# Halo rows on a quarter of the partitions per band, and features of 16 rows of 512

## The chip, the core and the metric

One core of a Trainium2 chip runs the kernel. The time is that of one launch on the device, in microseconds (us); the figure to be predicted is the median over runs of the changed kernel.

## The reference, cut to what matters

The input x has 8 images of 32 channels of 512 x 512 floats. Layer 0 normalises x over groups of two channels, blurs it with a separable 5 x 5 Gaussian (reflected at the borders) and adds the result to x. Layer 1 normalises again, quantises to 8 bits, and takes an "adder" convolution: minus the sum of |patch - w| over 32 input channels and 3 x 3 taps, for 32 output channels; that is scaled and added too.

```python
x = x + _L0_conv_ref(_gn(x))              # blur, 5 x 5
x = x + _L1_conv_ref(_gn(x), weight)      # -sum |q(x) - q(w)|, 3 x 3, 32 -> 32 channels
```

Since |a - w| = 2 max(a, w) - a - w, the second layer needs for each output channel, input channel and tap an elementwise maximum of the shifted image with a constant, and a sum over channels and taps, which a matmul does.

## The kernel before

**Layer 0** works on 128 groups of two channels. A channel's 512 rows are cut into 4 bands of 128 rows, one row to a partition, so that a group is 8 tiles of 128 x 512 floats (`rows_of`, four columns wider for the reflected border). The vertical part of the blur is a matmul over partitions. Rows of the bands above and below that reach into a band, its **halo**, don't lie in its partitions: they are copied by DMA into a tile `halo` (and, in the early stage, for the group's second channel into `halo_b`, which lies in a feature buffer), two rows above and two below, each once for every horizontal shift s from 0 to 4. That makes 20 partitions, with the 4 bands side by side in the columns. One matmul over 20 partitions with `halo_m` adds them.

`load_halo` (L350) issues these copies on SyncE's queue: ten DMAs per channel, each of 2 partitions x 3 bands x 512 floats (L353, L354).

**Layer 1** works on 64 chunks of 16 rows of each band. Partitions are 4 bands x 32 channels; `xt` holds 18 rows of 514 two-byte elements (bf16) per partition, the row with its border (QP = 514). A **feature** is one of 288 maxima per chunk, for an output channel and a tap (kh, kw): VectorE (L852, marked D in `PREP_MAKERS` and `LATE_MAKERS`) or ScalarE (L672, marked A, as Relu of x - w) reads 16 x 514 = 8224 elements in one run from row kh on (L852, L672), and writes them to one of 4 slots `feat_d` or 2 slots `feat_a`. The shift kw is taken by TensorE: `sum_feature` (L985) reads 512 columns of each row from column kw on, in 16 matmuls, four to each quarter of the output partitions. A chunk of the first 55 has 224 D and 64 A features, of the last 9 219 and 69.

**Order.** Three stages follow one another.
- *Early stage*: groups 0 to 17 of layer 0, while no features run. TensorE's order for a group (L956 on) is wide_pair 1, deviate_pair 0, wide_pair 2, deviate_pair 1, wide_pair 3, deviate_pair 2, wide_pair 0 of the next group, deviate_pair 3, with the matmuls of the group means (`group_mean`) between them. A `wide_pair` (L918) has, for each of two tiles, one matmul over 128 rows (L927) and one over the halo (L928); a `deviate_pair` (L930) has one for each tile (L934), which ends the tile (`tile_blurred`). wide_pair 0 and 2 wait for the halo of the first and second channel. Each float matmul shows as two records.
- SyncE's order in that stage (L427 on) is, for each group g: `halo_first` of g + 1, after deviate_pair 1 of g; the next load of x (`next_x`, L376); the store of the quantised group before (`store_q`, L381); `halo_second_apart` of g + 1, after deviate_pair 3 of g; and the store of g (`store_x1`, L372).
- *Steady stage*: 55 chunks, each beside two groups of layer 0 whose pieces stand at steps of the feature order (`BLUR_STEPS`, L327; `blur_piece`, L892). Here a tile takes five matmuls and one halo matmul (L912). SyncE's order (L450 on) is by unit of 36 features: store a unit, load the next residual; `halo_second` of a group stands before the second unit's store and waits until the group's tile 3 is blurred, `halo_first` of the next stands before the fourth's. The halo of the second channel is needed by tile 4's halo matmul.
- *Late stage*: the last 9 chunks, features alone.

`widen` (L776) and `clip_q` (L769) are VectorE's share of layer 0.

Of the kernel before, what the change touches and what calls it, by code (L numbers as in the profile page):

```python
# [72 lines left out]
X1_PARTS = len(X1_TILES)  # L73
PAIRS = TILES // 2


# [44 lines left out]
def shape_constants():  # L121
# [29 lines left out]
    halo_m = np.zeros((P, P))  # L151
    halo_m[:20] = halo.reshape(20, P)
    ident = np.eye(P)
# [45 lines left out]
def build(nc, x, weight, consts, out):  # L199
# [12 lines left out]
    with ctx:  # L212
# [3 lines left out]
        def sem(name):  # L216
            return ctx.enter_context(nc.semaphore(name))

        xt = sb("xt", [P, 2 * XT], BF16)
        feat_d = sb("feat_d", [P, D_SLOTS, FEAT], BF16)  # L220
        feat_a = sb("feat_a", [P, A_SLOTS, FEAT], BF16)
        res = sb("res", [P, 2, UNIT_COLS], F32)
# [7 lines left out]
        xin = sb("xin", [P, 2, TILES, XP], F32)  # L230
        halo = sb("halo", [20, BANDS, W], F32)
        q_int = sb("q_int", [P, TILES, XP], I16)
# [15 lines left out]
        blur_m = kept[:, 0:9 * P].rearrange("p (s k m) -> p s k m", s=3, k=3)  # L248
        halo_m = kept[0:20, 9 * P:10 * P]
        ident = kept[:, 10 * P:11 * P]  # L250
# [23 lines left out]
        pair_sum = rows_in(feat_d[:, 3, :])  # L274
        halo_b = feat_a[0:20, 0, :].bitcast(F32)[:, 0:BANDS * W].rearrange("p (t w) -> p t w", t=BANDS)

# [34 lines left out]
        passed = sem("passed")  # L311
        setup_v, setup_t, neg_ready = sem("setup_v"), sem("setup_t"), sem("neg_ready")

        block = ctx.enter_context(nc.Block())
# [30 lines left out]
        def _(sync):  # L345
# [4 lines left out]
            def load_halo(p, ch, to):  # L350
                t = ch * BANDS
                for s in range(5):
                    sync.dma_start(to[2 * s:2 * s + 2, 1:4, :], rows_of[p][P - 2:P, t:t + 3, s:s + W]).then_inc(halo_loaded[ch], 16)  # L353
                    sync.dma_start(to[10 + 2 * s:12 + 2 * s, 0:3, :], rows_of[p][0:2, t + 1:t + 4, s:s + W]).then_inc(halo_loaded[ch], 16)  # L354

# [126 lines left out]
            sync.wait_ge(x_loaded, 16 * (N_GROUPS + 2 - AHEAD))  # L482
            sync.wait_ge(halo_loaded[0], 160 * N_GROUPS + 160)

# [55 lines left out]
        def _(act):  # L540
# [119 lines left out]
            def iteration(k, prep, first):  # L660
# [4 lines left out]
                for i, who in enumerate(pattern.order):  # L665
# [3 lines left out]
                    if who == "A":  # L669
                        slot, used = pattern.a_table[a]  # L670
                        wait_counted(act, feat_a_free, made + (used + A_SLOTS))
                        nc.scalar.activation(feat_a[:, slot, :], xt[:, bass.ds(source + (tap // 3) * QP, FEAT)], ACT.Relu,  # L672
                                             bias=neg_qw[:, (u * FU + f) * TAPS + tap:(u * FU + f) * TAPS + tap + 1]).then_inc(feat_a_ready, 1)
                        a += 1
# [26 lines left out]
        def _(dve):  # L701
            nc.vector.memset(halo[:, :, :], 0.0)
            nc.vector.memset(halo_b, 0.0)
# [136 lines left out]
            def iteration(k, prep):  # L840
# [4 lines left out]
                for i, who in enumerate(pattern.order):  # L845
                    u, at = i // PER_UNIT, i % PER_UNIT
                    tap, f = at // FU, at % FU
                    half, step = i // HALF, i % HALF
                    if who == "D":
                        slot, used = pattern.d_table[d]  # L850
                        dve.wait_ge(feat_d_free, made + (used + D_SLOTS))  # L851
                        nc.vector.tensor_scalar(feat_d[:, slot, :], xt[:, bass.ds(source + (tap // 3) * QP, FEAT)],  # L852
                                                qw[:, (u * FU + f) * TAPS + tap:(u * FU + f) * TAPS + tap + 1], None, ALU.max).then_inc(feat_d_ready, 1)
                        d += 1
                    if prep:
                        prep_step(2 * k + half + AHEAD, half, step)
# [10 lines left out]
        def _(pe):  # L867
# [24 lines left out]
            def blur_piece(g, p, n, after_s=None):  # L892
# [16 lines left out]
                else:  # L909
                    if band == 0:  # L910
                        pe.wait_ge(halo_loaded[i // BANDS], 160 * g + 160)
                    nc.tensor.matmul(dst, halo_m, halo[:, band, :], start=False, stop=True).then_inc(tile_blurred, 1)  # L912

# [4 lines left out]
            def wide_pair(g, p, n):  # L918

                q = PAIRS * g + n  # L920
                if n % 2 == 0:
                    pe.wait_ge(wide_ready, 2 * g + n // 2 + 1)
                    pe.wait_ge(halo_loaded[n // 2], 160 * g + 160)
                if q >= 3:
                    pe.wait_ge(x1_ready, 2 * (q - 2))
                for i, kind, dst in early_tiles(g, n):
                    nc.tensor.matmul(dst, blur_m[:, 2, kind, :], wide[p % 2][:, i, :], start=True, stop=False)  # L927
                    nc.tensor.matmul(dst, halo_m, (halo_b if n // 2 else halo)[:, i % BANDS, :], start=False, stop=False)  # L928

# [55 lines left out]
            def sum_feature(u, tap, f, slot, feat, free):  # L985
                kw = tap % 3
                for s in range(SETS):
                    for r in range(RPB):
                        for j in range(QUAD):
                            at = ((SETS * j + s) * RPB + r) * QP + kw  # L990
                            ins = nc.tensor.matmul(sums[32 * j:32 * j + 32, u % 2, r * W:(r + 1) * W], sel[:, s * (FU + 1) + f, :], feat[:, slot, at:at + W],  # L991
# [85 lines left out]
```

## Time and profile before

| | us |
|---|---|
| median of 3 runs | 33721.99 (33687.02 to 33763.88) |
| the profiled execution | 33743.52 |
| its span in the profile | 33741.7 |
| VectorE busy | 33076.8 |
| ScalarE busy | 32565.7 |
| TensorE (matmuls) busy | 27322.9 |
| VectorE's features, 14291 | 32527.3 |
| ScalarE's features, 4141 | 29365.1 |

PE is TensorE, PEld its weight loads, DVE is VectorE, ACT ScalarE, SPq the queue of DMAs that SyncE issues. Busy times may overlap between engines; a share of the span is an average over stages, so that each stage is to be read by itself. In a timeline row "x2" is the number of records that were merged, and a bracket gives the idle time before it and what ended it; "issue" is time in which the engine waited for nothing that the profile shows. PEclk is TensorE's granted clock, 1.00 for 2.4 GHz and 0.50 for 1.2 GHz.

### The profile page before, as it was taken

The numbers are of one execution on the slowest core, as the hardware profiler recorded it, in microseconds if no ns is written. First come the engines' busy times: TensorE is split into PE (matmuls) and PEld (weight loads), VectorE is DVE, ScalarE is ACT, GpSimd is POOL, SyncE is SP. The second block draws the span as 40 slices with busy tenths as digits, with TensorE's granted clock in tenths as the row PEclk, the third lists the DMA queues.
The fourth block names the chain that finished last, engine by engine and source line by source line (L and its number), as shares of the span: only waits on it lengthen the run. The fifth ranks groups of instructions, "written<-read, shape, count | busy, mean of one in ns | idle before, by whom it ended". The sixth has DMA issues, their size and how long they took to land.

```text
span 33741.7 us, 745266 instructions
## 1 busy us (share of the span) xinstructions
PE 27322.9 (81%) x319724; PEld 9858.5 (29%) x320300; DVE 33076.8 (98%) x15360; ACT 32565.7 (97%) x7918; POOL 3035.5 (9%) x1161
## 2 busy tenths in 40 slices
PE   8888888888888888888888888888888888766666
PEld 2222222222222222222322222223222222222222
DVE  5999999999999999999999999999999999999999
ACT  5999999999999999999999999999999999999999
POOL 2110000101000011011000000100010001000000
PEclk8999999999999999999999999999999999999899
DMA  4111111111111111111111111111111111111110
GB/s 134 40 45 47 40 43 44 45 43 40 49 43 41 43 46 43 42 40 49 43 40 43 46 43 43 40 49 43 40 45 44 43 43 40 43 23 22 23 25 17
DMA packets 706863, 1447.61 MB, mean 43 GB/s; under 512 B 152852, under 2 KB 284436, under 8 KB 695376
## 3 DMA queue, kind: packets, MB, share of 16 engines
q1 hardware_dynamic: 703568, 1398.62, 16.4%
q8 instruction: 2685, 43.99, 0.6%
q14 instruction: 610, 5.00, 0.1%
HBM read 694.31 MB, written 672.14 MB: 40 GB/s over the span
## 4 chain that ended last, share of the span: by engine, by line
DVE 43%; issue 39%; PE 10%; ACT 6%; POOL 2%; DVEq 0%; ACTq 0%; DMA 0%; SPq 0%; POOLq 0%; PEld 0%
DVE feat_d L852 42%; ACT feat_a L672 6%; PE sums L991 6%; PE blurred L908 2%; POOL coef L498 1%; POOL spread L498 1%; PE blurred L912 1%; PE sums L927 0%; PE sums L928 0%; ACT res L609 0%; PE sums L934 0%; DVE q_int L771 0%; DVEq L851 0%; PE sums L1002 0%; PE blurred L927 0%
## 5 line engine op out<-in xcount | busy, mean ns | idle before, releaser
L852 DVE TENSOR_SCALAR feat_d<-xt,qw 128x8224 bf16 x14291 | 32527.3, 2354 | 244.6 <-PE sums L991 239.9
L672 ACT ACTIVATE feat_a<-xt,neg_qw 128x8224 bf16 (+1 forms) x4141 | 29365.1, 7155 | 701.4 <-PE sums L991 690.4
L991 PE MATMUL sums<-feat_d,sel 128*32 128x512 bf16 x228656 | 15600.7, 402 | 3842.0 <-DVE feat_d L852 3735.0
L991 PEld LDWEIGHTS sums<-feat_d,sel 128*32 128x32 bf16 x228656 | 5479.6, 100 | 14610.6 <-DVE feat_d L852 8574.3
L991 PE MATMUL sums<-feat_a,sel 128*32 128x512 bf16 x66256 | 4804.7, 414 | 1971.5 <-ACT feat_a L672 1967.5
L908 PE MATMUL blurred<-xin,kept 128*128 128x512 f32 x7040 | 3952.1, 643 | 0.0
L991 PEld LDWEIGHTS sums<-feat_a,sel 128*32 128x32 bf16 x66256 | 1658.2, 102 | 5002.2 <-ACT feat_a L672 2653.7
L498 POOL TENSOR_TENSOR spread<-x_stats,moment 128x1 f32<-128x1 f32 x257 | 779.1, 3031 | 24431.5 <-DVE moment L754 19893.4
L908 PEld LDWEIGHTS blurred<-xin,kept 128*128 128x128 f32 x7040 | 1062.3, 188 | 1523.4 <-issue 1486.9
L498 POOL TENSOR_TENSOR coef<-moment,neg_half 128x1 f32<-128x1 f32 x257 | 1259.6, 4901 | 1626.0 <-DVE moment L756 841.3
L912 PE MATMUL blurred<-halo,kept 20*128 20x512 f32 x1760 | 1022.4, 661 | 0.0
L908 PE MATMUL blurred<-xin,centre 128*128 128x512 f32 x1760 | 990.4, 645 | 0.0
L1002 PE MATMUL sums<-res,kept 128*128 128x512 f32 x2048 | 973.3, 598 | 0.0
L550 ACT ACTIVATE xin<-blurred,coef 128x512 f32<-128x512 f32 (+1 forms) x660 | 602.6, 913 | 77.3 <-PE blurred L912 77.3
L941 PE MATMUL blurred<-xt,sel 128*32 128x512 bf16 x9216 | 631.4, 395 | 0.9 <-DMA xt<-q_scratch 0.9
L609 ACT ACTIVATE res<-sums,bias 128x1024 f32<-128x1024 f32 x512 | 564.6, 1103 | 4.1 <-PE sums L1002 4.0
L498 POOL TENSOR_TENSOR coef<-moment,coef 128x1 f32<-128x1 f32 x386 | 558.3, 1446 | 68.9 <-POOL coef L498 68.7
L1002 PEld LDWEIGHTS sums<-res,kept 128*128 128x128 f32 x2048 | 394.5, 193 | 326.0 <-issue 253.1
L604 ACT ACTIVATE q_int<-xin,coef 128x4096 int16<-128x4096 f32 x120 | 457.0, 3809 | 12.5 <-POOL coef L498 12.5
L498 POOL TENSOR_TENSOR spread<-spread 128x1 f32<-128x1 f32 x257 | 438.5, 1706 | 46.1 <-POOL spread L498 46.1
L597 ACT ACTIVATE q_int<-xin,x_stats 128x4096 bf16<-128x4096 f32 x110 | 410.3, 3730 | 3.6
L584 ACT ACTIVATE q_int<-xin,x_stats 128x4096 bf16<-128x4096 f32 x110 | 409.4, 3722 | 1.8
(115 smaller groups left out, 4252.0 us busy)
## 6 DMA issues: line engine op xcount, KB each, us to landing
res<-x_scratch SPq DMA_DIRECT2D x4096, 64.0 KB, 2.1
out<-res SPq DMA_DIRECT2D x4096, 64.0 KB, 1.9
xin<-x SPq DMA_DIRECT2D x122, 2048.0 KB, 9.4
x_scratch<-xin SPq DMA_DIRECT2D x120, 2048.0 KB, 7.5
xt<-q_scratch SPq DMA_DIRECT2D x256, 578.2 KB, 9.4
q_scratch<-q_int SPq DMA_DIRECT2D x256, 514.0 KB, 8.9
halo<-xin SPq DMA_DIRECT2D x2310, 12.0 KB
xt<-x SPq DMA_DIRECT2D x8, 2048.0 KB, 9.4
```

Of the source, the lines that this page charges most:

```text
L498: return lambda: nc.gpsimd.tensor_tensor(o, a, b, op)
L550: nc.scalar.activation(rows_of[p][:, first:end, 2:2 + W], blurred[:, bank:bank + end - first, :], ACT.Identity, bias=coef1[:, p % 2, 1:2], ...
L597: nc.scalar.activation(junk(g), rows_of[p][:, :, 2:2 + W], ACT.Square, bias=x1_stats[:, 0:1], accum_out=x1_stats[:, 1:2]).then_inc(x1_seen, 1)
L604: nc.scalar.activation(q_int[:, :, 2:2 + W], rows_of[p][:, :, 2:2 + W], ACT.Identity, bias=coef2[:, 1:2], scale=coef2[:, 0:1]).then_inc(q_ ...
L609: nc.scalar.activation(res[:, u % 2, :], sums[:, u % 2, :], ACT.Identity, bias=bias[:, int(late), u:u + 1]).then_inc(sums_free, 1)
L672: nc.scalar.activation(feat_a[:, slot, :], xt[:, bass.ds(source + (tap // 3) * QP, FEAT)], ACT.Relu, bias=neg_qw[:, (u * FU + f) * TAPS + ...
L852: nc.vector.tensor_scalar(feat_d[:, slot, :], xt[:, bass.ds(source + (tap // 3) * QP, FEAT)], qw[:, (u * FU + f) * TAPS + tap:(u * FU + f) ...
L908: nc.tensor.matmul(dst, m, rows_of[p][:, i, s:s + W], start=(s == 0), stop=False)
L912: nc.tensor.matmul(dst, halo_m, halo[:, band, :], start=False, stop=True).then_inc(tile_blurred, 1)
L941: ins = nc.tensor.matmul(blurred[32 * j:32 * j + 32, r, :], sel[:, s * (FU + 1) + FU, :], xt[:, at:at + W], start=(tap == 0 and s == 0), s ...
L991: ins = nc.tensor.matmul(sums[32 * j:32 * j + 32, u % 2, r * W:(r + 1) * W], sel[:, s * (FU + 1) + f, :], feat[:, slot, at:at + W], start= ...
L1002: ins = nc.tensor.matmul(sums[:, u % 2, r * W:(r + 1) * W], ident, res[:, u % 2, r * W:(r + 1) * W], start=False, stop=True)
```

## The change

The halo of band b gets partitions 32 b to 32 b + 19 of its own, all bands in the same 512 columns. `halo_m` is repeated at these partitions, and a halo matmul reads its operands there. `load_halo` now issues one DMA per band border, shift and side: thirty per channel, each of 2 partitions x 512 floats. In `wide_pair` the two halo matmuls follow each other, behind the two others, on different quarters of the partitions. A feature has 16 rows of 512 elements: VectorE and ScalarE read from column kw on of each of 16 rows of 514, and write densely; TensorE reads at multiples of 512.

```diff
@@ -72,6 +72,7 @@
 PAIRS = TILES // 2
+HALO_LOADED = 16 * 2 * 5 * (BANDS - 1)
@@ -149,7 +150,8 @@
-    halo_m[:20] = halo.reshape(20, P)
+    for band in range(BANDS):
+        halo_m[32 * band:32 * band + 20] = halo.reshape(20, P)
@@ -217,8 +219,8 @@
-        feat_d = sb("feat_d", [P, D_SLOTS, FEAT], BF16)
-        feat_a = sb("feat_a", [P, A_SLOTS, FEAT], BF16)
+        feat_d = sb("feat_d", [P, D_SLOTS, ROWS * W], BF16)
+        feat_a = sb("feat_a", [P, A_SLOTS, ROWS * W], BF16)
-        halo = sb("halo", [20, BANDS, W], F32)
+        halo = sb("halo", [P, W], F32)
-        halo_m = kept[0:20, 9 * P:10 * P]
+        halo_m = kept[:, 9 * P:10 * P]
-        halo_b = feat_a[0:20, 0, :].bitcast(F32)[:, 0:BANDS * W].rearrange("p (t w) -> p t w", t=BANDS)
+        halo_b = feat_a[:, 0, :].bitcast(F32)[:, 0:W]
@@ -310,6 +312,14 @@
+        def taken(source, tap):
+            kh, kw = tap // 3, tap % 3
+            return xt[:, bass.ds(source + kh * QP, FEAT)].rearrange("p (r c) -> p r c", c=QP)[:, :, kw:kw + W]
+
+        def feature(feat, slot):
+            return feat[:, slot, :].rearrange("p (r c) -> p r c", c=W)
@@ -350,8 +360,10 @@
             def load_halo(p, ch, to):
                 t = ch * BANDS
                 for s in range(5):
-                    sync.dma_start(to[2 * s:2 * s + 2, 1:4, :], rows_of[p][P - 2:P, t:t + 3, s:s + W]).then_inc(halo_loaded[ch], 16)
-                    sync.dma_start(to[10 + 2 * s:12 + 2 * s, 0:3, :], rows_of[p][0:2, t + 1:t + 4, s:s + W]).then_inc(halo_loaded[ch], 16)
+                    for band in range(BANDS - 1):
+                        above, below = 32 * band + 32 + 2 * s, 32 * band + 10 + 2 * s
+                        sync.dma_start(to[above:above + 2, :], rows_of[p][P - 2:P, t + band, s:s + W]).then_inc(halo_loaded[ch], 16)
+                        sync.dma_start(to[below:below + 2, :], rows_of[p][0:2, t + band + 1, s:s + W]).then_inc(halo_loaded[ch], 16)
@@ -669,7 +681,7 @@
-                        nc.scalar.activation(feat_a[:, slot, :], xt[:, bass.ds(source + (tap // 3) * QP, FEAT)], ACT.Relu,
+                        nc.scalar.activation(feature(feat_a, slot), taken(source, tap), ACT.Relu,
@@ -849,7 +861,7 @@
-                        nc.vector.tensor_scalar(feat_d[:, slot, :], xt[:, bass.ds(source + (tap // 3) * QP, FEAT)],
+                        nc.vector.tensor_scalar(feature(feat_d, slot), taken(source, tap),
@@ -908,8 +920,9 @@
                     if band == 0:
-                        pe.wait_ge(halo_loaded[i // BANDS], 160 * g + 160)
-                    nc.tensor.matmul(dst, halo_m, halo[:, band, :], start=False, stop=True).then_inc(tile_blurred, 1)
+                        pe.wait_ge(halo_loaded[i // BANDS], HALO_LOADED * (g + 1))
+                    at = slice(32 * band, 32 * band + 20)
+                    nc.tensor.matmul(dst, halo_m[at, :], halo[at, :], start=False, stop=True).then_inc(tile_blurred, 1)
@@ -920,12 +933,14 @@
                 for i, kind, dst in early_tiles(g, n):
                     nc.tensor.matmul(dst, blur_m[:, 2, kind, :], wide[p % 2][:, i, :], start=True, stop=False)
-                    nc.tensor.matmul(dst, halo_m, (halo_b if n // 2 else halo)[:, i % BANDS, :], start=False, stop=False)
+                for i, kind, dst in early_tiles(g, n):
+                    at = slice(32 * (i % BANDS), 32 * (i % BANDS) + 20)
+                    nc.tensor.matmul(dst, halo_m[at, :], (halo_b if n // 2 else halo)[at, :], start=False, stop=False)
@@ -983,11 +998,10 @@
             def sum_feature(u, tap, f, slot, feat, free):
-                kw = tap % 3
-                            at = ((SETS * j + s) * RPB + r) * QP + kw
+                            at = ((SETS * j + s) * RPB + r) * W
```

The final wait on SyncE and the memset of `halo` follow the new shape and count.

## Rows read from the trace of the kernel before

**Rows 1.** Busy time by stage: us, PE, PEld, DVE, ACT, POOL (instructions), PEclk, DMA share, GB/s

```profile
44.00:692.00 648.00, 570.70 (x1066) 197.12 (x1066) 344.36 (x258) 356.60 (x359) 178.68 (x156) 0.82 0.40 134
...
20000.00:21000.00 1000.00, 827.92 (x9661) 295.31 (x9676) 990.74 (x462) 972.61 (x241) 90.23 (x36) 0.96 0.17 44
```

**Rows 2.** Waits, whole span: us in total, times, longest us

```profile
ACT feat_a L672 <- PE sums L991: 690.4, 412, 9.6
...
DVE feat_d L852 <- PE sums L991: 239.9, 200, 5.1
```

**Rows 3.** Groups by line and shape: busy us, mean ns, idle before

```profile
L852 DVE TENSOR_SCALAR feat_d<-xt,qw 128x8224 bf16 x14291 | 32527.3, 2354 | 244.6 <-PE sums L991 239.9 <-PEq L982 2.8
L672 ACT ACTIVATE feat_a<-xt,neg_qw 128x8224 bf16 x4072 | 28877.7, 7155 | 696.9 <-PE sums L991 690.4 <-PEq L983 4.2
...
L771 DVE TENSOR_SCALAR q_int<-q_int 128x4096 bf16<-128x4096 int16 x128 | 156.0, 1219 | 15.2 <-ACT q_int L604 15.2
...
L735 DVE TENSOR_SCALAR qw<-qw,small 128x288 f32<-128x288 f32 x1 | 0.4, 370 | 0.0
...
L736 DVE TENSOR_SCALAR qw<-qw 128x288 f32<-128x288 f32 x1 | 0.3, 310 | 0.0
```

**Rows 4.** SyncE's queue, early stage, in order of time: start us, us

```profile
300.01 0.38 SPq L348 DMA_DIRECT2D xin<-x  x1
...
308.38 1.90 SPq L354 DMA_DIRECT2D feat_a<-xt  x1
...
312.39 0.64 SPq L354 DMA_DIRECT2D feat_a<-xt  x1
...
326.50 0.66 SPq L353 DMA_DIRECT2D halo<-xin  x1
...
332.53 0.62 SPq L354 DMA_DIRECT2D halo<-xin  x1
```

**Rows 5.** TensorE, early stage, in order of time: start us, us, idle before

```profile
61.48 1.91 PE L927 MATMUL blurred<-feat_d,kept 128*128 128x512 f32 x2
...
66.55 1.98 PE L934 MATMUL sums<-xin,centre 128*128 128x512 f32 x4
...
314.63 2.04 PE L927 MATMUL sums<-feat_d,kept 128*128 128x512 f32 x2 [6.00 <-issue]
...
322.61 3.78 PE L934 MATMUL blurred<-xt,centre 128*128 128x512 f32 x4
...
327.65 1.12 PE L928 MATMUL sums<-feat_a,kept 20*128 20x512 f32 x2
328.70 1.12 PE L927 MATMUL sums<-feat_d,kept 128*128 128x512 f32 x2
...
340.89 0.59 PE L889 MATMUL scal<-spread,kept 128*128 128x1 f32 x2
...
681.77 1.98 PE L934 MATMUL sums<-xin,centre 128*128 128x512 f32 x4
```

**Rows 6.** The window view after that gap, columns as in rows 1

```profile
314.60:326.20 11.60, 11.57 (x13) 3.52 (x14) 3.58 (x2) 2.78 (x2) 0.00 (x0) 0.50 0.46 165
326.60:333.00 6.40, 6.40 (x16) 2.08 (x15) 4.13 (x5) 1.19 (x2) 3.98 (x3) 1.00 0.07 15
```

**Rows 7.** TensorE, one group of the steady stage: start us, us, idle before

```profile
20250.31 1.12 PE L912 MATMUL blurred<-halo,kept 20*128 20x512 f32 x2
...
20272.61 1.12 PE L912 MATMUL blurred<-halo,kept 20*128 20x512 f32 x2
...
20275.29 1.06 PE L991 MATMUL sums<-feat_d,sel 128*32 128x512 bf16 x16 [0.58 <-DVE feat_d L852]
```

**Rows 8.** SyncE's queue, the same stretch

```profile
20251.52 0.71 SPq L353 DMA_DIRECT2D halo<-xin  x1
...
20257.64 0.62 SPq L354 DMA_DIRECT2D halo<-xin  x1
```

**Rows 9.** SyncE's queue at the start

```profile
30.42 0.87 SPq L353 DMA_DIRECT2D halo<-xin  x1
```

More of the change, by code:

```diff
@@ L482, in _ @@
             sync.wait_ge(x_loaded, 16 * (N_GROUPS + 2 - AHEAD))
-            sync.wait_ge(halo_loaded[0], 160 * N_GROUPS + 160)
+            sync.wait_ge(halo_loaded[0], HALO_LOADED * (N_GROUPS + 1))
         @block.gpsimd
@@ L701, in _ @@
         def _(dve):
-            nc.vector.memset(halo[:, :, :], 0.0)
+            nc.vector.memset(halo[:, :], 0.0)
             nc.vector.memset(halo_b, 0.0)
@@ L922, in wide_pair @@
                     pe.wait_ge(wide_ready, 2 * g + n // 2 + 1)
-                    pe.wait_ge(halo_loaded[n // 2], 160 * g + 160)
+                    pe.wait_ge(halo_loaded[n // 2], HALO_LOADED * (g + 1))
                 if q >= 3:
```

## The prediction

> **What bounds the kernel now.** First the windows by stage [rows 1]. There are two regimes. Between 20000 and 21000 us VectorE is busy 990.74 of 1000 us, ScalarE 972.61 and TensorE 827.92: VectorE sets the pace, and the two waits that it or ScalarE has on TensorE are small over the whole span, 239.9 and 690.4 us [rows 2]. In the early stage, 44 to 692 us, no features run; TensorE is busiest with 570.70 of 648 us, VectorE and ScalarE are little over half busy. So the edit to the features is to be priced on VectorE's instruction, and the edit to the halo on the early stage's loop.
>
> Then the lines by shape [rows 3]. A feature on VectorE takes 2354 ns for 8224 elements, on ScalarE 7155 ns. What an element costs can be read off its neighbours. Two instructions on 288 floats differ only in that one reads its scalar from a tile, as the feature does: 370 against 310 ns, so the pointer costs 60 ns. The clip, without one, takes 1219 ns for 4096 two-byte elements in 8 rows of 512. (2354 - 60 - 1219) / (8224 - 4096) = 0.2604 ns per element, and 152 ns are fixed.
>
> Then SyncE's queue and TensorE in the early stage [rows 4, 5]. A halo transfer on 2 partitions occupies the queue for 0.62 us and the next starts 0.67 us after it (nine steps from 326.50 to 332.53), so that ten end at 333.15; a load of x on 128 partitions takes 0.38. The queue's second half of a group ended its last issue at 313.03, and TensorE, idle for 6.00 us, starts the pair that needs it at 314.63: some 1.57 us to land. So **the issue of halo transfers already lies on the early stage's path**. Last TensorE's clock [rows 6]: in the 11.6 us after that gap 0.50 was granted (the lower level), from 326.6 on 1.00; four float matmuls (two records each) start in the 7.98 us from 314.63 to 322.61, so one takes 2.0 us at the one level, and 1.05 (327.65 to 328.70) at the other [rows 5].
>
> **The change part by part.**
>
> *Features of 16 x 512.* 32 of 8224 elements go. VectorE: 32 x 0.2604 = 8.3 ns; the tables of makers give it 55 x 224 + 9 x 219 = 14291 features, so 14291 x 8.3 = **119 us**. ScalarE: at most 7155 / 8224 = 0.87 ns per element, 28 ns x 4141 = 115 us; both engines shrink alike, and neither becomes the bound. I take 119 us off. What could spoil it is the read. The clip starts its rows 4 bytes past a multiple of 8 and pays nothing, and a feature with kh = 1 starts 1028 bytes on; but no VectorE instruction of the trace starts at an odd two-byte element, as every feature with kw = 1 will, in all 16 rows: 55 x 74 + 9 x 73 = 4727 of them. Bounds: nothing, or half the rate, 8192 x 0.2604 = +2133 ns each, 10.08 ms in all. A gain beyond 8.3 ns has no place, since the rate is already the full one. The nearest rows (clip, kh = 1) say nothing; I take that, and make the other end a rival. More rows per instruction: 8 rows cost the clip nothing visible (152 ns fixed; 160 in one row of 288 floats, if each of these costs twice 0.26), so 16 get nothing; had they 8 ns, the gain would be gone and the total 119 us higher.
>
> The Trainium skill contradicts itself here. "Advanced Engine Details and Errata", section 2x-1p Requirements, asks for a start address that is 4-byte aligned, and 4x takes over that condition, which speaks against this change. "Vector Engine (DVE) Microarchitecture Reference", section 5.1, says that 4-byte alignment makes no difference. By the first the sum below would be the half-rate rival's, by the second it stands; no run here shows it yet.
>
> *TensorE's features* read columns at a multiple of 512 instead of kw further: the 16 matmuls take 1.06 us and TensorE waits for VectorE ahead of them [rows 7], so nothing that they gain or lose is on the path: zero; without that cover, a gain, which nothing excludes, would stay inside the 239.9 us that VectorE waits for TensorE at all.
>
> *The halo transfers.* Ten per half of a group become thirty, of 2 partitions x 1 row instead of 2 x 3. Their price is not in the trace. Lower bound: the 0.38 us of the x load, with the 0.05 us between issues 0.43; or, if the 0.67 went by rows, a third, 0.22. Upper: up to 1.90 us, which single issues took beside a load of x [rows 4]. The nearest row is the present halo issue, equal in partitions and queue; bytes don't set it, since 2 MB take 0.38. I take 0.67, so a half takes 29 x 0.67 + 0.62 = 20.05 us instead of 6.65.
>
> *Early stage, per group.* SyncE's first half for the next group (halo_first) waits for the second deviate pair; wide_pair 0 needs it. The second half (halo_second_apart) waits for the fourth deviate pair, behind wide_pair 0; wide_pair 2 needs it, and the second deviate pair follows. So the loop is: 0.11 us to wake (322.61 + 3.78 to 326.50) + 20.05 + 1.57 = 21.73, then wide pair, means and deviate pair, then 21.73 again, then wide pair and deviate pair. The other TensorE work lies under the transfers, as do the store and load of x that SyncE issues between the halves (0.4 us each). Halo matmuls that run two at a time leave three float matmuls to a wide pair: 6.0 us at the low clock, and 3.6 to 3.8 for a deviate pair, some 0.9 for the means (0.59 and a second pair overlapping it); at the high clock 3.15, 1.8 and 0.45. Together 20.1 or 10.35. TensorE will idle some 15 us ahead of each; after 6.00 us of idling it got 11.6 us at 0.50 [rows 5, 6], which covers either piece. So the low clock: 43.5 + 20.1 = **63.6 us a group**. Now it is (681.77 - 66.55) / 17 = 36.2. 17 x 27.4 = 466 us.
>
> *Start.* The first half's issue begins at 30.42 [rows 9]; sixty issues take 2 x 20.05 and some 1 us that the first three now lose, so that the second half has landed at 73.1 (30.42 + 41.1 + 1.57), and wide_pair 2 of group 0, now at 61.48 [rows 5], starts 12 us later. VectorE and ScalarE are not the bound: under 360 us of 648 [rows 1].
>
> *Two halo matmuls in a row* alone would take 2 to 4 us off a group; that is in the 20.1. If they don't overlap: 17 x 2 x 2.0 = +68 us.
>
> *Steady stage.* halo_second starts as soon as tile 3 of a group is blurred: at 20251.52 in one group, its last of ten issued at 20257.64 + 0.62 [rows 8]. The halo matmul that needs it, of tile 4, runs at 20272.61 [rows 7], 21.1 us after the first issue. Thirty would have landed after 20.05 + 1.57 = 21.6: 0.5 us late, in 110 halves. Behind it wait TensorE's features; VectorE has four slots, 9.4 us, and TensorE waits for it (0.58 us in the row). So zero; without that cover 110 x 0.5 = 55 us. halo_first has until the next half, and the unit stores behind both on the queue wait for ScalarE anyway.
>
> **Sum**, against the profiled execution's 33743.5: + 466 + 12 - 119 = 34102.5. The median shown lies 21.5 lower, so **34080 us** (rounded), 1.1% slower. What a measurement of this kernel can tell from no change is about 0.2%, 67 us.
>
> **The rivals.**
>
> *Half rate at odd elements.* VectorE takes two elements per cycle on 4727 features: 34080 + 10083 = 44160 us; a smaller penalty gives something between. For it: the unaligned read is new. Against it: 4 bytes past a multiple of 8 cost the clip nothing. Chance 0.13. The Trainium skill's 2x-1p Requirements, named above, would bring this about.
>
> *Cheap issues, no change.* At 0.43 us a half takes 12.9 us, and if TensorE keeps its high clock a group takes 2 x (12.9 + 1.68) + 10.35 = 39.5: 33743.5 + 56 + 5 - 119 - 21.5 = 33664. For it: 0.38 for far more data. Against: those use all partitions; with the low clock a group takes 49.3 and the total is 33830. Chance 0.07.
>
> *Faster.* If the issue goes by rows, 0.22 us each, thirty take the time of ten, the loop only loses the overlapped halo matmuls (18 x 2.1 = 38 us), and 33743.5 - 38 - 119 - 21.5 = 33565. The point from which it decides: early growth equals 119 us at 42.5 us a group, that is at 0.32 us per issue with the low clock, 0.48 with the high one. No 2-partition issue of rows 4 is under 0.62. Chance 0.05.
>
> *The change doesn't do what it says*: the halo matmuls don't overlap, 34080 + 68 = 34148, inside my case.
>
> **Numbers.** My case 0.75: from 33914 (high clock, 17 x 9.75 = 166 less) to 34290 (no overlap 68, contended issues at 2.6 us a group 44, steady waits 55 and a little more). The range goes down to 33660 to take in cheap issues at either clock; it leaves out the half rate (0.13) and the faster case (0.05). Faster 0.05, same 0.07, slower 0.88.
>
> **What would show it.** Right: feature rows of 2346 and 7128 ns with all kw alike; the early stage ending near 1170 us instead of 692, SyncE's queue nearly full of halo issues of 0.62 us in it, TensorE at 0.50. Wrong: two groups of VectorE durations by kw, or issues under 0.45 us, or an early stage that ends before 810 us.

## The result, and the profile after

The changed kernel takes **33919.83 us** in the median of five runs (33904.15 to 33959.36), the kernel before, on the same chip, 33738.5 us: ratio 1.0059, 95% interval 1.0046 to 1.0072. It is slower, as forecast, and inside the range, but by 0.6% and not by 1.1%. The profiled execution took 33959.36 us, the slowest of the five; its span is 33957.6 us.

Where the time went is seen in one row. The first feature of VectorE, which ended the early stage of the kernel before at 723.7 us, starts 352 us later. The timelines of VectorE before and after (start us, us; the first row is merged from 67 features, the second from 2):

```profile
723.73 152.26 DVE L852 TENSOR_SCALAR feat_d<-xt,qw 128x8224 bf16 x67 [2.76 <-PEq L982]
```

```profile
1076.22 4.62 DVE L864 TENSOR_SCALAR feat_d<-xt,qw 128x8192 bf16 x2 [1.85 <-PEq L997]
```

From there to the end the kernel before had 33741.7 - 723.7 = 33018.0 us, the changed one 33957.6 - 1076.2 = 32881.4: some 137 us come back in these two executions. The windows by stage of the changed kernel (columns as in [rows 1], to which they answer; the early stage now reaches to 1060):

```profile
44.00:1060.00 1016.00, 465.06 (x1068) 175.24 (x1068) 344.29 (x257) 363.50 (x368) 178.30 (x156) 0.71 0.26 89
20000.00:21000.00 1000.00, 827.10 (x9714) 295.87 (x9730) 992.46 (x463) 973.17 (x245) 89.70 (x36) 0.95 0.18 45
```

In the early stage VectorE, ScalarE and POOL do as much as before (344 and 364 us busy, against 344 and 357), only spread over 1016 us; TensorE does less, 465 us against 571. No engine bounds it by itself. What sets it is a loop through SyncE's queue and TensorE: the thirty transfers of a half are issued, the last one lands, and TensorE works off the piece that waited for them. The queue, in order of time, answers to [rows 4]:

```profile
306.46 0.59 SPq L365 DMA_DIRECT2D halo<-xin  x1
307.10 0.56 SPq L366 DMA_DIRECT2D halo<-xin  x1
...
324.05 0.56 SPq L366 DMA_DIRECT2D halo<-xin  x1
324.80 0.39 SPq L358 DMA_DIRECT2D xt<-x  x1
...
334.05 0.86 SPq L365 DMA_DIRECT2D feat_a<-xin  x1
334.96 1.21 SPq L366 DMA_DIRECT2D feat_a<-xin  x1
...
352.57 0.56 SPq L366 DMA_DIRECT2D feat_a<-xin  x1
...
360.95 0.62 SPq L365 DMA_DIRECT2D halo<-xt  x1
...
379.51 0.58 SPq L366 DMA_DIRECT2D halo<-xt  x1
```

The queue issues without a pause from 306.46 to 324.61, thirty transfers of 0.56 us, 0.605 apart. Not every half is as quick: the next begins with 0.86 and 1.21 us (334.05, 334.96), the one after it has 0.63 from start to start. Over the 34 halves of the stage, one takes 18.1 to 20.1 us, 18.94 in the mean, from its first issue to the end of its last; TensorE starts 1.20 us behind that (352.57 + 0.56 to 354.33; the median of the 34). TensorE meanwhile (answers to [rows 5]):

```profile
75.03 1.99 PE L949 MATMUL sums<-xin,centre 128*128 128x512 f32 x4
...
354.33 3.55 PE L940 MATMUL sums<-feat_d,kept 128*128 128x512 f32 x4 [15.00 <-issue]
357.81 1.13 PE L943 MATMUL sums<-feat_a,kept 20*128 20x512 f32 x4
358.86 1.99 PE L949 MATMUL sums<-xin,centre 128*128 128x512 f32 x4
360.69 0.28 PE L901 MATMUL scal<-spread,kept 128*128 128x1 f32 x2
...
361.05 1.96 PE L940 MATMUL blurred<-feat_d,kept 128*128 128x512 f32 x4
362.94 1.13 PE L943 MATMUL blurred<-feat_a,kept 20*128 20x512 f32 x4
...
381.28 3.72 PE L940 MATMUL sums<-feat_d,kept 128*128 128x512 f32 x4 [15.08 <-issue]
...
388.26 1.88 PE L940 MATMUL sums<-feat_d,kept 128*128 128x512 f32 x4
...
1034.69 1.98 PE L949 MATMUL sums<-xin,centre 128*128 128x512 f32 x4
```

Three things are to be seen. TensorE idles some 15 us ahead of each piece that needs a halo. "x4" on the halo rows is two matmuls of two records each, in 1.05 us (357.81 to 358.86), while the two wide ones take 1.89 at the high clock (361.05 to 362.94): the halo matmuls do run two at a time. And the wide matmuls behind the wait take 3.5 to 3.7 us, twice as long, but what follows is at full speed already. So it is behind 25 of the 36 waits of TensorE of more than 4 us in this stage (counted in the trace); behind the other 11 the halo pair still takes its 2.08 us. The window view says the same by the granted clock:

```profile
338.95:354.30 15.35, 0.38 (x2) 0.30 (x3) 9.23 (x5) 8.55 (x6) 4.22 (x2) 0.55 0.03 10
354.33:357.90 3.57, 3.57 (x6) 1.24 (x6) 0.00 (x0) 0.00 (x0) 0.00 (x0) 0.55 1.02 371
357.90:366.20 8.30, 8.30 (x26) 3.28 (x26) 4.14 (x5) 1.30 (x2) 4.00 (x3) 1.00 0.26 90
```

The loop, from the deviate pair at 75.03 to the one at 1034.69, takes (1034.69 - 75.03) / 17 = 56.5 us a group. It was 36.2. Issue and landing of two halves, 2 x (18.94 + 1.20), are 40.3 of the 56.5.

The groups by shape, which answer to [rows 3], and VectorE's waits for TensorE, to [rows 2]:

```profile
L864 DVE TENSOR_SCALAR feat_d<-xt,qw 128x8192 bf16 x14291 | 32441.4, 2348 | 190.7 <-PE sums L1005 187.0 <-PEq L997 1.9
L684 ACT ACTIVATE feat_a<-xt,neg_qw 128x8192 bf16 x4072 | 28737.5, 7121 | 653.7 <-PE sums L1005 649.1 <-PEq L998 3.3
```

```profile
DVE feat_d L864 <- PE sums L1005: 187.0, 158, 5.1
```

### The profile page after: what moved, and what is told of

It reads as the page before. It is cut to its first block, busy times and chain, and to the rows that moved or that the text cites. A ratio compares the mean times of both kernels' runs of the same rounds, so it can differ in the third digit from the quotient of the medians.

```text
span 33957.6 us, 751168 instructions
## 1 busy us (share of the span) xinstructions
PE 26972.4 (79%) x319724; PEld 9739.4 (29%) x320300; DVE 32988.3 (97%) x15360; ACT 32422.0 (95%) x7918; POOL 3017.3 (9%) x1161
## 4 chain that ended last, share of the span: by engine, by line
DVE 44%; issue 37%; PE 10%; ACT 6%; POOL 2%; DVEq 0%; SPq 0%; ACTq 0%; DMA 0%; POOLq 0%; PEld 0%
DVE feat_d L864 43%; PE sums L1005 6%; ACT feat_a L684 5%; PE blurred L920 2%; POOL coef L510 1%; POOL spread L510 1%; PE blurred L925 1%; PE sums L940 0%; DVEq L863 0%; DVE q_int L783 0%; DVE feat_d L813 0%; ACT res L621 0%; PE blurred L940 0%; PE sums L949 0%; PE sums L943 0%
## 5 line engine op out<-in xcount | busy, mean ns | idle before, releaser
L864 DVE TENSOR_SCALAR feat_d<-xt,qw 128x8192 bf16 x14291 | 32441.4, 2348 | 190.7 <-PE sums L1005 187.0
L684 ACT ACTIVATE feat_a<-xt,neg_qw 128x8192 bf16 (+1 forms) x4141 | 29222.8, 7121 | 658.2 <-PE sums L1005 649.1
L1005 PEld LDWEIGHTS sums<-feat_d,sel 128*32 128x32 bf16 x228656 | 5400.4, 100 | 14882.4 <-DVE feat_d L864 8981.9
L1005 PE MATMUL sums<-feat_a,sel 128*32 128x512 bf16 x66256 | 4683.7, 407 | 1752.6 <-ACT feat_a L684 1750.4
L940 PE MATMUL sums<-feat_d,kept 128*128 128x512 f32 x192 | 135.8, 846 | 351.5 <-issue 341.6
L609 ACT ACTIVATE q_int<-xin,x_stats 128x4096 bf16<-128x4096 f32 x110 | 410.4, 3731 | 3.6
```

What stands on the lines that cost most here:

```text
L609: nc.scalar.activation(junk(g), rows_of[p][:, :, 2:2 + W], ACT.Square, bias=x1_stats[:, 0:1], accum_out=x1_stats[:, 1:2]).then_inc(x1_seen, 1)
L684: nc.scalar.activation(feature(feat_a, slot), taken(source, tap), ACT.Relu, bias=neg_qw[:, (u * FU + f) * TAPS + tap:(u * FU + f) * TAPS + ...
L864: nc.vector.tensor_scalar(feature(feat_d, slot), taken(source, tap), qw[:, (u * FU + f) * TAPS + tap:(u * FU + f) * TAPS + tap + 1], None, ...
```

## The experiments

The medians of the kernel before differ between sessions (33738, 33692, 33630 and 33642 us), so each run is compared by its ratio to the kernel before on its own chip.

| run | median us | ratio (95%) | first feature at us |
|---|---|---|---|
| kernel before | 33738.5 | 1 | 723.7 |
| changed kernel | 33919.8 | 1.0059 (1.0046 to 1.0072) | 1076.2 |
| features alone | 33562.1 | 0.9966 (0.9952 to 0.9979) | 717.2 |
| halo alone | 34034.7 | 1.0105 (1.0090 to 1.0121) | 1071.3 |
| thirty transfers, unpaired | 34068.5 | 1.0113 (1.0097 to 1.0128) | 1206.4 |
| pairs, ten transfers | 33530.6 | 0.9952 (0.9939 to 0.9966) | 662.7 |
| all kw = 0 | 33414.7 | 0.9941 (0.9926 to 0.9956) | 723.9 |
| all kw = 1 | 33573.1 | 0.9985 (0.9976 to 0.9995) | 722.7 |
| twelve transfers | 33477.8 | 0.9959 (0.9945 to 0.9972) | 732.1 |
| thirty, reordered | 33900.6 | 1.0080 (1.0064 to 1.0095) | 1138.2 |
| features, reordered | 33525.8 | 0.9964 (0.9951 to 0.9978) | 701.6 |
| features alone, again | 33529.3 | 0.9963 (0.9949 to 0.9976) | 715.2 |
| twelve transfers, again | 33557.1 | 0.9974 (0.9964 to 0.9985) | 731.0 |

### The two parts by themselves

Features alone: the kernel before with these edits of the change.

```diff
-        feat_d = sb("feat_d", [P, D_SLOTS, FEAT], BF16)
+        feat_d = sb("feat_d", [P, D_SLOTS, ROWS * W], BF16)
...
+                        nc.vector.tensor_scalar(feature(feat_d, slot), taken(source, tap),
...
+                            at = ((SETS * j + s) * RPB + r) * W
```

`feat_a` and ScalarE's read change in the same way.

> The kernel before with the features of 16 rows of 512 alone; the halo as before. My theory: the change's loss is all in the early stage (the first feature starts 352 us later than before) and its gain (some 137 us behind that) comes from the features. Then the first feature starts within 10 us of where it did before (723.7 us), and the total is 110 to 150 us less than before, some 33600 us, ratio 0.996. Rival: only VectorE's shorter instruction counts (14291 x 6 ns = 86 us) and the other 50 us of the gain come from the halo matmuls that sit on other quarters: 70 to 95 us less.

Halo alone: the same edits undone in the changed kernel.

> The changed kernel with the features of before (8224 elements): only the halo part. My theory: all of the loss and none of the gain, + 340 to 360 us, some 34090 us; early stage ends as in the changed kernel, the mean of a VectorE feature is 2354 ns again, VectorE's waits for TensorE are near 245 us again. Rival, as above: some 50 us of the steady gain stay, + 290 to 310 us.

Features alone: 33562.1 against 33691.6, 130 us less, and the early stage ends where it did; in a second run on another chip it was 33529.3 against 33642.2, 113 less. Halo alone: 343 us more, the early stage ends at 1071 us, 348 us later than in the kernel before (1071.3 - 723.7). The parts add up within their uncertainty (-0.34% and +1.05% against +0.59%, each uncertain by 0.13 to 0.16%, some 50 us).

That uncertainty is as large as the 50 us that the rival gives to the halo's new place, so these totals don't exclude it. Two later runs on one chip do: behind the first feature, the profiled executions with the new halo place (twelve transfers, again) and with the features alone (again) take 33544.6 - 731.0 = 32813.6 and 33527.5 - 715.2 = 32812.3 us.

Of the 130 us, 86 are VectorE's instruction (below). The other 40 or so go with waits, and are not explained: VectorE waited for TensorE 240 us in the kernel before, 168 with the features alone, 187 in the changed kernel, and 199 with the old features and the new halo. But the same kernel with twelve transfers waited 114 us in one execution and 155 in the other, so a difference of 40 us in this row is no evidence of a cause.

### The number of transfers and the pairs

Thirty transfers, unpaired: features as changed, the halo layout and matmuls of before, its transfers cut by band.

```diff
-                    sync.dma_start(to[2 * s:2 * s + 2, 1:4, :], rows_of[p][P - 2:P, t:t + 3, s:s + W]).then_inc(halo_loaded[ch], 16)
+                    for band in range(BANDS - 1):
+                        sync.dma_start(to[2 * s:2 * s + 2, band + 1, :], rows_of[p][P - 2:P, t + band, s:s + W]).then_inc(halo_loaded[ch], 16)
...
```

The rows below a band are cut in the same way.

> Features of 16 x 512 and the halo layout of before (20 partitions, 4 bands side by side, one halo matmul after each wide one), but its ten transfers per channel are cut into thirty of one band each. It parts the number of transfers from the pairing of the matmuls. My theory: the issue sets the early loop, 2 x (30 x 0.605 + 1.7) + 2 x 4.2 + 0.45 + 2 x 1.8 with the high clock = 52 to 58 us a group against 54.4 in the changed kernel: the first feature starts 2 to 5 us a group later than there, 1090 to 1160 us, the total is 20 to 90 us above the changed kernel. Rival: the new layout itself (operands on other quarters, 60 more partitions) costs the time, and cutting the transfers alone leaves the early stage near 720 to 800 us.

Pairs, ten transfers: the changed kernel without two thirds of its transfers (it leaves out the halo of two borders of three, and waits for the smaller count).

```diff
-                    for band in range(BANDS - 1):
+                    for band in range(1):
```

> The changed kernel with the transfers of the first band border alone, ten per channel instead of thirty; the halo of two borders of three is left out of the blur. It keeps the pairs of halo matmuls and takes back the number of transfers. My theory: the loop is 2 x (10 x 0.605 + 1.7) + 10.35 = 26 us, or what VectorE and ScalarE need if that is more, against 36.2 before; the early stage ends 60 to 180 us before that of the kernel before, first feature at 540 to 660 us, total 200 to 320 us below the kernel before. Rival: the pairs change nothing on the path; first feature near 720 us.

Cutting the transfers, on the old layout, puts the first feature at 1206 us, 489 us later than the features alone: so the number of issues, not the layout, costs the time. That first feature is 46 us later than I had allowed, and the total is 0.54% above the changed kernel's ratio, some 180 us, where 20 to 90 were expected. The pairs are worth 130 us there (1206.4 - 1076.2), 7.7 us a group instead of 2 to 5. With ten transfers the pairs bring 54 us against the features alone (717.2 - 662.7), and both expectations were missed: the first feature was to start by 660 us, and the total is 161 us (0.48%) below the kernel before and not 200 to 320. Against the features alone, on the same chip, only 32 of the 54 us show in the total (33562.1 - 33530.6). The loop of 26 us that was expected did not come: the groups are some 34 us apart. TensorE in the run with thirty unpaired transfers shows why the pairs were worth more than a matmul's time:

```profile
450.38 2.05 PE L936 MATMUL blurred<-feat_d,kept 128*128 128x512 f32 x2 [13.40 <-issue]
452.36 2.07 PE L937 MATMUL blurred<-feat_a,kept 20*128 20x512 f32 x2
...
458.36 3.78 PE L943 MATMUL sums<-xt,centre 128*128 128x512 f32 x4
...
462.41 1.10 PE L936 MATMUL sums<-feat_d,kept 128*128 128x512 f32 x2
```

```profile
450.38:461.90 11.52, 11.52 (x12) 3.48 (x13) 0.00 (x0) 0.00 (x0) 0.00 (x0) 0.50 0.49 177
462.00:468.00 6.00, 6.00 (x18) 2.46 (x17) 3.34 (x5) 1.30 (x2) 3.19 (x3) 0.99 0.02 7
```

Here both halo matmuls behind the wait take 2.07 us at all of 35 waits of more than 4 us: the low clock lasts 11.5 us at this one, over the whole piece on the path, against mostly 3.6 us in the changed kernel.

### What brings the clock back

Two things differ between these: the order (wide, halo, wide, halo against wide, wide, halo, halo), and that the halo matmuls run two at a time. One run parts them: thirty transfers on the old layout, the matmuls of a pair reordered.

```diff
                 for i, kind, dst in early_tiles(g, n):
                     nc.tensor.matmul(dst, blur_m[:, 2, kind, :], wide[p % 2][:, i, :], start=True, stop=False)
+                for i, kind, dst in early_tiles(g, n):
                     nc.tensor.matmul(dst, halo_m, (halo_b if n // 2 else halo)[:, i % BANDS, :], start=False, stop=False)
```

> The run with thirty transfers on the old layout, but each pair's two wide matmuls first and its two halo matmuls behind them, on the same 20 partitions, so that they don't run at once. It parts the order of the matmuls from their running two at a time. In the run with the old order TensorE had some 12 us of the low clock after each wait, in the changed kernel mostly 3.7. Theory A: the order (two matmuls over 128 rows next to each other) brings the clock back; then the low stretch is under 6 us, and the first feature starts at 1095 to 1130 us. Theory B: running two at a time brings it back; then it stays at some 12 us, and the first feature starts at 1190 to 1215 us as with the old order (1206).

The first feature starts at 1138 us: 68 us earlier than in the old order, 62 later than with the halo matmuls two at a time, and outside both theories' figures (8 us above theory A's, 52 below theory B's). At 19 of 36 waits the clock is back after 3.7 us with the halo matmuls one after the other (two in 1.91 us, 433.47 to 435.38), against none of 35 in the old order, so the order alone can do that:

```profile
429.82 3.72 PE L936 MATMUL blurred<-feat_d,kept 128*128 128x512 f32 x4 [14.06 <-issue]
433.47 1.98 PE L938 MATMUL blurred<-feat_a,kept 20*128 20x512 f32 x4
435.38 1.98 PE L944 MATMUL sums<-xt,centre 128*128 128x512 f32 x4
```

```profile
429.80:433.47 3.67, 3.65 (x4) 1.16 (x4) 0.00 (x0) 0.00 (x0) 0.00 (x0) 0.51 1.03 373
433.47:442.00 8.53, 8.53 (x24) 3.73 (x24) 2.57 (x5) 1.29 (x2) 2.62 (x2) 1.00 0.24 84
...
395.90:409.60 13.70, 11.73 (x17) 4.71 (x18) 2.12 (x4) 0.00 (x0) 1.74 (x3) 0.50 0.51 179
```

It doesn't at the other 17: from 395.9 to 409.6 us the same run has 0.50 granted throughout. So theory A holds for part of the waits, and about half of the pairs' worth (62 of 130 us) is their running two at a time, be it by the matmul's time or by the clock (25 of 36).

With ten transfers the same reordering is a cheap edit.

> Features of 16 x 512, the halo of before (ten transfers, 20 partitions), and in each early pair the two wide matmuls first, then the two halo matmuls one after the other. If the order brings TensorE's high clock back sooner, as the run with thirty transfers and this order showed against the one without, then the mean granted clock between 100 and 650 us rises above 0.81 and the first feature starts 15 to 60 us before that of the features alone (717 us): 655 to 700 us, and the total is lower by as much. Rival: where the waits of TensorE are only some 6 us, as here, the order changes nothing; first feature 710 to 725 us, total the same as the features alone.

> The features alone once more, to stand beside the two others on one chip: 0.3 to 0.4% below the kernel before, first feature near 717 us.

On one chip, the mean granted clock between 100 and 650 us is 0.84 with the new order and 0.81 without, and the first feature starts at 701.6 and 715.2 us. The 14 us are a little less than the 15 to 60 expected, and the totals (33525.8 and 33529.3) don't tell them apart. They are more than the same kernel differs by from one execution to the next (717.2 and 715.2 us with the features alone, 732.1 and 731.0 with twelve transfers). But the rival is right on the waits that it speaks of: in the window below, the halo matmuls stay slow behind all 8 waits of more than 4 us with the new order, and behind all 4 with the old. What the new order gains lies behind the waits of 1 to 4 us: none of the float matmuls there is slow at 14 of 22, against 8 of 21. The two windows, new order first:

```profile
100.00:650.00 550.00, 451.62 (x926) 177.48 (x924) 302.96 (x229) 317.30 (x318) 164.18 (x138) 0.84 0.44 148
```

```profile
100.00:650.00 550.00, 482.16 (x919) 168.46 (x917) 305.64 (x230) 314.11 (x320) 166.76 (x139) 0.81 0.43 147
```

### Reads at an odd element

> Features of 16 x 512 with the halo of before (as the run with the features alone), but every feature reads from column 0 of its rows: the shift kw is left out. My theory: a read that starts at an odd two-byte element keeps the rate and costs one cycle more per row and port, 8.3 ns per feature; then the mean of a VectorE feature falls from 2346 to 2343 ns and the total by some 40 us against the features alone. Rival: the 16 rows themselves or other work cost what is missing of the 8.3 ns; then the mean and the total stay.

```diff
-            kh, kw = tap // 3, tap % 3
+            kh, kw = tap // 3, 0
```

This is against the features alone; the second run has 1 in place of 0.

> The same with every feature read from column 1, an odd element. My theory: mean 2353 to 2354 ns, that is 8 ns more than with column 0 for all 14291, and the total 70 to 130 us above the run with column 0. Rival of the prediction (half the rate at odd elements): mean near 4480 ns and some 30 ms more.

The groups of VectorE's features, of the run with the features alone, with all kw = 0, and with all kw = 1 (busy us, mean ns):

```profile
L860 DVE TENSOR_SCALAR feat_d<-xt,qw 128x8192 bf16 x14291 | 32442.0, 2346 | 173.4 <-PE sums L998 167.6 <-PEq L990 3.5
```

```profile
L860 DVE TENSOR_SCALAR feat_d<-xt,qw 128x8192 bf16 x14291 | 32402.8, 2347 | 87.7 <-PE sums L998 77.5 <-PEq L990 2.7
```

```profile
L860 DVE TENSOR_SCALAR feat_d<-xt,qw 128x8192 bf16 x14291 | 32527.4, 2355 | 138.6 <-PE sums L998 134.7 <-PEq L990 2.7
```

The mean of one was to fall from 2346 to 2343 ns and did not: it moves by some ns from run to run of the same instruction (2348 in the changed kernel, 2346 with the features alone, 2350 with twelve transfers), while the total busy time of these three stays within 1.1 us (32441.4, 32442.0 and 32442.5). Read by that: all kw = 1 against all kw = 0 is 124.6 us, 8.7 ns for each of 14291; a third of them at kw = 1 costs 39.2 us, 8.3 ns for each of 4727. All kw = 1 is where the kernel before was, 32527.3.

The trace of the changed kernel alone says the same, and parts the odd start from any shift. From start to start of two features without a wait between them it has 2262.7 ns in the mean for kw = 0, 2262.9 for kw = 2, which starts at an even element, and 2271.2 for kw = 1; the kernel before has 2271.2 to 2271.3 for all three. So the rate is kept, and **a read of 16 rows that starts at an odd element costs as much as the 32 elements saved**. Whether it is paid by the row was not tried: every feature has 16.

In totals all kw = 0 is 0.22 to 0.25% below the features alone (75 to 85 us, on another chip and uncertain by some 70), where 40 were expected. The two runs on one chip differ by 158 us, more than the 70 to 130 expected; the 34 us beyond the 124.6 go with waits for TensorE, 77.5 and 134.7 us, the row that differed by 41 us between two executions of one kernel. The prediction's rival, half the rate, would have been near 4480 ns. The Trainium skill ("Vector Engine (DVE) Microarchitecture Reference", section 5.1) says that 4-byte alignment makes no difference to the mode; these runs agree, with 8.3 to 8.7 ns per instruction beside it.

### Fewer transfers for the same rows

If the number of issues sets the early loop, the same halo in fewer transfers should take the loss back. On its quarter a band's halo rows are put in the order side, row, shift; one transfer then reads a row five times, shifted by one column each time, onto 5 partitions: 12 transfers per channel.

```diff
-                for s in range(5):
+                for r in range(2):
                     for band in range(BANDS - 1):
-                        above, below = 32 * band + 32 + 2 * s, 32 * band + 10 + 2 * s
-                        sync.dma_start(to[above:above + 2, :], rows_of[p][P - 2:P, t + band, s:s + W]).then_inc(halo_loaded[ch], 16)
+                        above, below = 32 * band + 32 + 5 * r, 32 * band + 10 + 5 * r
+                        sync.dma_start(to[above:above + 5, :], shifted(rows_of[p][P - 2 + r:P - 1 + r, t + band, 0:W])).then_inc(halo_loaded[ch], 16)
...
+                return bass.AP(rows.tensor, rows.offset, [list(rows.ap[0]), [1, 5], *[list(d) for d in rows.ap[1:]]])
```

> The changed kernel with the halo rows in another order on their quarter (side, row, shift instead of side, shift, row), so that one transfer takes a row with all five shifts onto 5 partitions: 12 transfers per channel instead of 30, nothing left out. My theory: the number of issues sets the early loop; at 0.56 to 0.62 us each twelve take 7.3 us, the first feature starts at 650 to 690 us, and the total is 33500 to 33560 us, below the features alone by up to 60 us and below the kernel before by 0.4 to 0.6%. Rival: an issue's price goes by partitions or bytes (5 rows of 2 KB instead of 2), the early stage ends later than 724 us, and the total is above that of the features alone.

> The run with twelve transfers of 5 partitions once more, on the same chip as the features alone. Its first feature started at 732 us, 15 us later than theirs, since its issue costs 0.71 us instead of 0.61. My theory: the steady stage is the same, so it is 5 to 25 us slower than the features alone, which five rounds may not tell from none. Rival: the halo matmuls on other quarters help the steady stage, and it is 20 us or more faster.

SyncE's queue with twelve transfers:

```profile
428.64 0.72 SPq L368 DMA_DIRECT2D halo<-xt  x1
429.41 0.68 SPq L369 DMA_DIRECT2D halo<-xt  x1
...
436.52 0.67 SPq L369 DMA_DIRECT2D halo<-xt  x1
```

An issue takes 0.67 us here, 0.71 with the gap, against 0.605 for 2 partitions of one row: it costs a little more with more partitions, and twelve take 8.5 us. Both signs that were named for the rival came (an end later than 724 us, a total above that of the features alone), though the price rose by 0.1 us and not with the rows, which are 5 instead of 2. The early stage ends at 732 us, 15 us after that of the features alone, not 30 to 70 before. So 344 of the 352 us are taken back, and the theory on the number of issues holds, but no more is won: the first run's total looked lower than the features alone, and side by side on one chip it is 28 us higher (33557.1 against 33529.3, no run of the one within those of the other), 16 of them ahead of the first feature. The whole halo layout with twelve transfers is worth nothing over the old one.

**The version that beats both** is the change's features with the halo of before: 0.34 and 0.37% below the kernel before in two sessions.

## Why the prediction was right, and which terms were off

Right: that halo issues lie on the early stage's path (halo alone: + 343 us, and the first feature 348 us later); that the halves are serial with a wide and a deviate pair; that the overlap works; that VectorE keeps its rate at odd elements; and that what the features give back is smaller. The size was off by nearly a factor of two. The loop is 56.5 us a group instead of 63.6, 17 x 7.1 = 121 us in all, from three terms of the sum:

- *"I take 0.67."* A half takes 18.94 us in the mean, against 20.05; most transfers are 0.605 to 0.63 apart, and the nearest row had 3 rows of bands in it. 2 x 1.1 = 2.2 us a group, 38 us in all.
- *1.57 us to land.* It was the price of a transfer of 3 rows; behind these it is 1.20. 0.7 us a group, 13 in all.
- *"11.6 us at 0.50, which covers either piece."* It was the step that failed as a reading: that row was of the old order of the matmuls, and the change itself reorders them. Where the clock comes back early the piece behind a wait takes 6.4 and 7.0 us (354.33 to 360.69, 381.28 to 388.26), not 9.6 and 10.5, and that is so at 25 of 36 waits. The 4.2 us a group that are left, 70 in all, are of that size (25 of 36 times 3.2 + 3.5 is 4.7). So the early stage grew by 17 x 20.3 = 345 us and 8 at the start, against 466 + 12.

Two more terms were off behind the early stage:

- *119 us for the features.* Of 124.5 us (32527.3 - 32402.8) the reads at kw = 1 take 39.2 back, and 85.9 stay in the changed kernel (32527.3 - 32441.4). "The nearest rows say nothing" was the wrong choice for the 4727 features, though by 8 ns and not by 2133. Of the signs of being wrong, "two groups of VectorE durations by kw" did come, 8.5 ns apart.
- *Waits of VectorE.* Some 50 us of them went, which the sum had at zero. No run shows why.

By the sum + 352 - 137 = + 215 us in the profiled executions, against 33743.5 + 359 forecast. All of these but the features pushed the same way, so the result is not inside the range because errors cancelled; but the result lies only 6 us above 33914, the lower end of the prediction's own case, and that end had been worked out from a high clock throughout, which did not come (0.71 granted in the mean of the stage, idle times included).

The steady stage's halo_second, priced at nothing, cost next to nothing: thirty transfers have landed 18.2 + 1.2 us after the start, mostly inside the 21.1 us. Between 2000 and 31000 us the halo matmuls waited for it 2.2 us in 14 waits, and their weight loads 13.6 us in 24.

## What to carry to other kernels

Count the issues of a queue before the bytes: here a transfer of a few rows took some 0.6 us of its queue, more than the load of a whole group of x (0.39 us), and tripling them on a loop that waits for them cost 489 us, of which the overlap and the order of the matmuls behind gave back 130. An access that saves columns by starting at an odd two-byte element can pay the saving back without losing its rate; test it with the shift left out and with the shift everywhere. A duration at a given clock belongs to the order of the work around it: where a change reorders that work, take both levels as ends of the range.

## What had not been expected of the hardware

After an idle time of mostly 12 to 16 us TensorE had the double times for 8 us at least wherever wide and halo matmuls alternated (35 of 35 waits, thirty unpaired; 11.5 us in the window shown), and often for only 3.7 us where two wide ones came first, whether the halo matmuls behind them ran two at a time (25 of 36, changed kernel) or not (19 of 36, thirty reordered). After some 6 us of idling, in the changed kernel's order with ten transfers, the halo pair was still slow at 13 of 14 waits, as at 314.57 in that run (below). So the order is not all that decides. Within one kernel the outcome goes with the length of the idle time ahead: with the halo alone the pair was slow behind all 8 waits of 15.5 us and more, and behind none of the other 28; with twelve transfers behind all 16 waits of 5.1 to 5.5 us, and behind none of the 16 of 4.5 to 4.9. But these lengths are no rule: in thirty reordered the clock came back early behind waits of 13.2 to 14.7 us and not behind others of 12.6 to 14.2. What decides was not tried.

```profile
314.57 3.75 PE L940 MATMUL sums<-feat_d,kept 128*128 128x512 f32 x4 [6.32 <-issue]
318.26 2.08 PE L943 MATMUL sums<-feat_a,kept 20*128 20x512 f32 x4
320.27 3.53 PE L949 MATMUL sums<-xin,centre 128*128 128x512 f32 x4
...
324.00 1.96 PE L940 MATMUL blurred<-feat_d,kept 128*128 128x512 f32 x4
```
